# Turning the GRU state to node order with transposing DMAs, with tables of their own for the first and the last graphs

### What is the reference?

```
A = (adj != 0)
h = relu(layernorm(x))
for l in range(5):
    m   = h @ weight[l]
    agg = A^T m                        # over the nodes
    h   = gru_cell(agg, h, w_ih, w_hh, b_ih, b_hh)
out = x + h * mask
```

### What does the change do?

The state is split into two fp16 parts while it is still features x nodes (`h16`, kept where the candidate `n_t` was), and two transposing DMAs on SyncE's queue write them to `gn_hi` and `gn_lo`. This holds for the turns after steps 0 to 3 in graphs 0 to 6; the last graph, and the turn for the output after step 4, stay on TensorE. All order tables are rewritten and now name graphs by number: a head, a table for g = 1 to 5, and a tail for the last two graphs. In the head, graph 0's adjacency columns are issued ahead of the weights, the weight products (`fold`) come later, and TensorE runs 20 small products (`warm`) around the first gather.

```diff
 SP_HEAD = [
-    "front x 0, front weights, front cols 0, front cols 1, front x 1, front cols 2, front cols 3",
...
+    "0 x 0, 0 x 1, 0 cols 0, 0 cols 1, 0 cols 2, 0 cols 3, 0 cols 4, 0 cols 5, 0 cols 6, 0 cols 7",
+    "0 weights, 0 rows 0, 1 x 0, 1 x 1, 0 rows 1, 0 rows 2, 1 cols 0, 0 mask, 0 rows 3, 0 rows 4",
...
 PE_HEAD = [
-    "front eps 0, front fold 0, front fold 1, front fold 2, front gather 0 0 0",
...
+    "0 warm 0, 0 warm 1, 0 warm 2, 0 warm 3, 0 warm 4, 0 warm 5, 0 warm 6, 0 warm 7, 0 warm 8",
+    "0 warm 9, 0 warm 10, 0 warm 11, 0 warm 12, 0 eps 0, 0 gather 0 0 0, 0 warm 13, 0 warm 14",
+    "0 warm 15, 0 warm 16, 0 warm 17, 0 warm 18, 0 warm 19, 0 gather 0 0 1, 0 eps 1",
...
+        h16 = n_t.rearrange("p c n -> p (c n)").bitcast(F16).rearrange("p (c a n) -> p c a n", c=NC, a=2)
...
+            def turn_state(g, s, c):
+
+                if g == B - 1:
+                    return
+                sp.wait_ge(h16_lo_done, nth(h16_lo_done, g, 2 * s + c + 1))
+                for part, nodes in enumerate((gn_hi, gn_lo)):
+                    sp.dma_start(nodes[:, tiles(c), :], h16[:, c, part, :], transpose=True
+                                 ).then_inc(gn_in[c], 16)
...
-                pe.wait_ge(gn_lo_done, nth(gn_lo_done, g, 2 * s + part + 1))
+                if s == 0 or g == B - 1:
+                    pe.wait_ge(gn_lo_done, nth(gn_lo_done, g, 2 * s + part + 1))
+                else:
+                    pe.wait_ge(gn_in[part], nth(gn_in[part], g, 32 * s))
...
             def state_turn(g, s, c):
+                if s < L - 1 and g < B - 1:
+                    return
...
+            def keep_warm(f, k):
+
+                pe.matmul(bank[4][:, G3:G3 + P], ident[:, :], ident[:, :], start=True, stop=True)
...
             def nodes_hi(g, s, c):
+                if g < B - 1:
+                    act.wait_ge(h_new, nth(h_new, g, 2 + 2 * s + c + 1))
+                    act.activation(h16[:, c, 0, :], h[:, half(c)], ACT.Copy, scale=HSCALE
+                                   ).then_inc(h16_hi_done, 1)
+                    return
...
             def nodes_lo(g, s, c):
-                if s < L - 1:
+                if s < L - 1 and g < B - 1:
+                    dve.wait_ge(h16_hi_done, nth(h16_hi_done, g, 2 * s + c + 1))
+                    dve.scalar_tensor_tensor(h16[:, c, 1, :], h[:, half(c)], HSCALE, h16[:, c, 0, :],
+                                             ALU.mult, ALU.subtract).then_inc(h16_lo_done, 1)
+                elif s < L - 1:
```

More of the change, by code:

```diff
@@ L17 @@
 HSCALE = 1024.0
-AHEAD = {"last": -1, "gru": 0, "late": 0, "front": 1, "next": 2}
+MIDDLE = range(1, 6)
 SP_HEAD = [
-    "front x 0, front weights, front cols 0, front cols 1, front x 1, front cols 2, front cols 3",
[L24 to L27, removed]
[7 rows of a table added]
@@ L28 @@
 ]
 SP_ORDER = [
-    "front cols 7, last store 1, gru mask, front rows 5, next cols 0, next x 0, next x 1",
-    "next cols 1, front rows 6, front rows 7, next rows 0, next rows 1, next rows 2, next cols 2",
-    "next cols 3, next cols 4, next cols 5, next rows 3, gru store 0, next cols 6, next rows 4",
[4 rows of a table added]
+]
+SP_TAIL = [
[3 rows of a table added]
 ]
 PE_HEAD = [
-    "front eps 0, front fold 0, front fold 1, front fold 2, front gather 0 0 0",
[3 rows of a table removed]
-    "front fold 4, front mlp1 7, front hidT 0, front hidT 1, front hidT 2, front hidT 3",
@@ L42 @@
-    "front mlp2 0, front hidT 4, front mlpT 0, front hidT 5, front mlp2 1, front hidT 6",
-    "front mlpT 1, front hidT 7, front mlp2 2, front mlpT 2, front mlp2 3, front mlpT 3",
[8 rows of a table removed]
[33 rows of a table added]
 ]
 PE_ORDER = [
[25 rows of a table removed]
[20 rows of a table added]
+]
+PE_TAIL = [
[30 rows of a table added]
 ]
 ACT_HEAD = [
-    "front weights 0, front norm 0 0, front input 0 0, front norm 0 1, front input 0 1",
-    "front weights 1, front adj 0, front weights 2, front adj 1, front weights 3, front adj 2",
-    "front adj 3, front weights 4, front norm 0 2, front adj 4, front input 0 2, front adj 5",
@@ L86 @@
[L86 to L91, removed]
[4 rows of a table removed]
@@ L96 @@
[L96 to L100, removed]
[28 rows of a table added]
 ]
 ACT_ORDER = [
[3 rows of a table removed]
-    "front square 1, front square 2, front square 3, gru hT 0 1, front sigmoid 0, front sigmoid 1",
@@ L108 @@
-    "gru agg 1 0, front hidT 0, gru agg 1 1, front sigmoid 2, front sigmoid 3, front hidT 1",
[3 rows of a table removed]
-    "front hidT 4, front sigmoid 6, front sigmoid 7, gru hT 1 1, front hidT 5, front mlp2 2",
[8 rows of a table removed]
-    "next norm 0 1, front gather 2 0, front gather 2 1, next input 0 1, next adj 2",
-    "front conv 2 0, gru r 4 1, next adj 3, front conv 2 1, gru z 4 1, gru 1-z 4 1, next adj 4",
-    "gru n 4 1, next adj 5, front norm 4 0, front h0n 0",
[15 rows of a table added]
+]
+ACT_TAIL = [
[21 rows of a table added]
 ]
 DVE_HEAD = [
-    "front eps, front stats 0 0, front var 0 0, front stats 0 1, front var 0 1, front weights 0",
@@ L128 @@
-    "front weights 1, front biases, front adj 0, front weights 2, front stats 0 2, front adj 1",
-    "front var 0 2, front stats 0 3, front weights 3, front var 0 3, front input 0 0, front adj 2",
-    "front adj 3, front input 0 1, front adj 4, front input 0 2, front adj 5, front input 0 3",
-    "front weights 4, front adj 6, front adj 7, next stats 0 0, front edge 0, next var 0 0",
[3 rows of a table removed]
-    "front msq 1, front edge 3, front hidT 0, front rms 2, front hidT 1, front rms 3, front msq 2",
-    "front weights 6, front edge 4, front rms 4, front rms 5, front msq 3, front hidT 2",
@@ L137 @@
-    "front hidT 3, front edge 5, front mlpT 0, front rms 6, front rms 7, front stats 1 0",
-    "front var 1 0, front hidT 4, front hidT 5, front edge 6, front mlpT 1, front stats 1 1",
-    "front var 1 1, front stats 2 0, front var 2 0, front mlpT 2, front centre 0, front hidT 6",
-    "front hidT 7, front affine 0, front stats 1 2, front edge 7, front input 1 0",
-    "front stats 2 1, front var 1 2, front var 2 1, front centre 1, front mlpT 3, front stats 1 3",
-    "front var 1 3, front affine 1, next edge 0, front input 1 1, front stats 2 2, front var 2 2",
@@ L143 @@
-    "front centre 2, front turn1 0, front affine 2, next edge 1, front input 1 2, front stats 2 3",
-    "front var 2 3, front centre 3, front affine 3, front input 1 3, next edge 2, front turn1 1",
-    "front gather 1 0, next edge 3, front gather 1 1, front convT 1 0, front stats 3 0",
-    "front var 3 0, front stats 3 1, front var 3 1, front convT 1 1, front stats 3 2",
-    "front var 3 2, front stats 3 3, front input 2 0, front var 3 3, front input 2 1",
-    "front input 2 2, front input 2 3, next adj 0, next adj 1, next input 0 0, front gather 2 0",
@@ L149 @@
-    "front gather 2 1, next input 0 1, next adj 2, next adj 3, front convT 2 0, front convT 2 1",
-    "front stats 4 0, front var 4 0, front stats 4 1, next adj 4, front var 4 1, front stats 4 2",
-    "front var 4 2, front stats 4 3, front var 4 3, front h0n 0, front h0n 1",
[37 rows of a table added]
 ]
 DVE_ORDER = [
-    "front adj 5, last hT 4 1, front edge 4, late h0n 1, front adj 6, front adj 7, gru agg 0 0",
-    "front edge 5, gru agg 0 1, next stats 0 0, gru rhn 0 0, next var 0 0, next stats 0 1",
[3 rows of a table removed]
-    "gru hT 0 1, front rms 1, front msq 1, gru agg 1 0, front hidT 0, front rms 2, front rms 3",
@@ L161 @@
-    "gru agg 1 1, front mlp1 4, front hidT 1, gru rhn 1 0, gru narg 1 0, front mlp1 5, gru zn 1 0",
-    "gru h 1 0, front msq 2, front hidT 2, front rms 4, front rms 5, gru rhn 1 1, front hidT 3",
-    "front mlpT 0, gru hT 1 0, front mlp1 6, front mlp1 7, gru narg 1 1, front msq 3, gru zn 1 1",
-    "gru h 1 1, front rms 6, front hidT 4, front rms 7, gru hT 1 1, front hidT 5, front mlpT 1",
-    "front stats 1 0, front var 1 0, gru agg 2 0, gru agg 2 1, gru rhn 2 0, front hidT 6",
[13 rows of a table removed]
[19 rows of a table added]
+]
+DVE_TAIL = [
[24 rows of a table added]
@@ L179 @@
 ]
 POOL_HEAD = [
-    "front power 0 0, front power 0 1, front power 0 2, front power 0 3, next power 0 0",
-    "next power 0 1, front rms 0, front silu 0, front silu 1, front rms 1, front silu 2",
-    "front silu 3, front rms 2, front silu 4, front silu 5, front rms 3, front silu 6",
-    "front silu 7, front power 1 0, front skip 0, front power 1 1, front power 2 0, front skip 1",
-    "front power 1 2, front power 2 1, front skip 2, front power 1 3, front power 2 2",
-    "front skip 3, front power 2 3, front power 3 0, front power 3 1, front power 3 2",
@@ L188 @@
-    "front power 3 3, front power 4 0, front power 4 1, front power 4 2, front power 4 3",
[11 rows of a table added]
 ]
 POOL_ORDER = [
-    "late power 4 0, late power 4 1, gru split 0 0, gru split 0 1, gru zh 0 0, next power 0 0",
```

(54 more changed lines are left out.)

### Where does the old version spend its time?

How to read it: one execution, slowest core, us unless ns; L and a number is a source line. 1 busy time by engine, 2 the same in 40 slices (tenths; PEclk the granted TensorE clock), 3 DMA queues, 4 the chain that set the end, 5 groups by cost and what they waited for, 6 DMA issues and landing times.

```text
span 1218.3 us, 17133 instructions
## 1 busy us (share of the span) xinstructions
PE 1152.3 (95%) x5626; PEld 831.2 (68%) x5626; DVE 870.4 (71%) x2020; ACT 689.9 (57%) x1263; POOL 514.4 (42%) x522
## 2 busy tenths in 40 slices
PE   4677999999999999999999999999999999997997
PEld 3565666786777777777667767777777777675554
DVE  5876677677785887778876877858877777854445
ACT  5435465475655766475654756456654756544433
POOL 1441466315643356425653255423564147422332
PEclk9878999999999999999999999999999999998999
DMA  7332400045001620026000540017100330000000
GB/s 258 122 95 81 143 29 1 2 132 180 1 1 36 209 68 1 1 87 208 18 2 1 171 141 1 1 38 240 36 1 0 123 120 1 2 1 18 1 1 18
DMA packets 40055, 78.74 MB, mean 65 GB/s; under 512 B 4768, under 2 KB 23200, under 8 KB 39968
## 3 DMA queue, kind: packets, MB, share of 16 engines
q1 hardware_dynamic: 38864, 76.60, 19.4%
q10 hardware_dynamic: 1104, 1.05, 0.3%
HBM read 73.44 MB, written 4.19 MB: 64 GB/s over the span
## 4 chain that ended last, share of the span: by engine, by line
PE 86%; DVE 7%; ACT 3%; DMA 1%; issue 1%; POOL 1%; SPq 1%; DVEq 0%; ACTq 0%
PE bank L677 21%; PE bank L529 19%; PE bank L531 18%; PE bank L530 18%; PE bank L535 7%; PE bank L545 1%; DVE stats L945 1%; DVE gru_work L1082 1%; DMA adj_rows<-in_adjT_dram 1%; DVE adjT_lo L993 1%; DVE gn_lo L1094 1%; DVE gru_work L1075 1%; ACT gn_hi L902 1%; SPq L502 1%; DVE h L1089 1%
## 5 line engine op out<-in xcount | busy, mean ns | idle before, releaser
L677 PE MATMUL bank<-edges,gn_hi 128*128 128x512 fp8e4 x640 | 244.3, 382 | 3.8 <-DVE gn_lo L1094 3.8
L1184 POOL TENSOR_TENSOR gru_work<-gru_work,h 128x512 f32<-128x512 f32 x80 | 104.3, 1304 | 336.6 <-ACT gru_work L887 336.6
L677 PE MATMUL bank<-edges,gn_lo 128*128 128x512 fp8e4 x640 | 243.3, 380 | 0.0
L529 PE MATMUL bank<-adjT_hi,fn_hi 128*128 128x512 f32 x384 | 157.5, 410 | 3.5 <-DVE fn_lo L980 2.8
L1157 POOL TENSOR_TENSOR rstd<-vareps,neghalf 128x4 f32<-128x4 f32 (+1 forms) x90 | 92.1, 1023 | 156.4 <-DVE vareps L955 154.5
L531 PE MATMUL bank<-adjT_lo,fn_hi 128*128 128x512 f32 x384 | 152.3, 397 | 0.0
L530 PE MATMUL bank<-adjT_hi,fn_lo 128*128 128x512 f32 x384 | 152.3, 397 | 0.0
L677 PEld LDWEIGHTS bank<-edges,gn_hi 128*128 128x128 f16 x640 | 62.6, 98 | 88.0 <-issue 26.0
L1060 DVE SCALAR_TENSOR_TENSOR s_lo<-bank,s_hi 128x512 fp32r<-128x512 f32 x80 | 55.2, 690 | 91.8 <-ACT s_hi L876 91.8
L1192 POOL TENSOR_TENSOR h_lo<-h,h_hi 128x512 fp32r<-128x512 f32 x80 | 111.5, 1394 | 6.7
L529 PE MATMUL bank<-h_hi,w_hi 128*128 128x512 f32 x240 | 104.1, 434 | 6.4 <-DVE gn_lo L1094 4.1
(11 more groups left out here) (128 smaller groups left out, 2671.8 us busy)
## 6 DMA issues: line engine op xcount, KB each, us to landing
adj_rows<-in_adj_dram SPq DMA_DIRECT2D x64, 512.0 KB, 3.6
adj_cols<-in_adjT_dram SPq DMA_DIRECT2D x58, 512.0 KB, 3.6
xb<-in_x_dram SPq DMA_DIRECT2D x16, 256.0 KB, 5.3
out_dram<-xb SPq DMA_DIRECT2D x16, 256.0 KB, 4.1
hid<-in_adjT_dram SPq DMA_DIRECT2D x2, 512.0 KB, 8.6
gru_work<-in_W_dram ACTq DMA_DIRECT2D x2, 256.0 KB, 4.9
adj_rows<-in_adjT_dram SPq DMA_DIRECT2D x1, 512.0 KB, 7.6
sig_or_convT<-in_adjT_dram SPq DMA_DIRECT2D x1, 512.0 KB, 9.6
```

The lines of the kernel that those rows point to most:

```text
L529: pe.matmul(ps, wh, mh, start=start, stop=False)
L677: last = pe.matmul(P_S[c][:, :], piece[:, m, :], edges[:, g % 2, m, half(c)], start=(m == 0 and piece is gn_hi), stop=(m == KT - 1 and pie ...
L1184: pool.tensor_tensor(z_t[:, c, :], z_t[:, c, :], h[:, half(c)], ALU.mult).then_inc(old_part_done, 1)
```

### How fast was the old version?

| | us | share of the span |
|---|---|---|
| time, median of 3 | 1218.97 (1218.1 to 1220.31) | |
| profiled execution's own time | 1220.11 | |
| its span | 1218.3 | |
| TensorE matmuls busy | 1152.3 | 95% |
| VectorE busy | 870.4 | 71% |
| ScalarE busy | 689.9 | 57% |
| GpSimd busy | 514.4 | 42% |

### What did the forecast say?

The prediction took TensorE, busy 129.1 of 130 us in the middle, to bound the kernel: 1219 - 25 (transposes) + 3 (waits) - 5 (start) - 3 (tail) = 1189 us, range 1176 to 1206.

### What happened to the run time?

Slower: a run takes 1.7% more time than it did.

The changed kernel took 1241.22 us (median of 4, 1235.33 to 1242.88), the kernel before on the same chip 1219.38 us: 1.017 times as long, 95% interval 1.0148 to 1.0191. The profiled execution's own time is 1240.14 us, its span 1238.3 us, 20.0 us more than before.

What follows compares the result with a forecast made beforehand.

Steps and rivals of the forecast that it cites:

- What leaves TensorE there shortens the span: Graphs 0 to 6, turns of layers 1 to 4: removing 56 groups of four transposes, about 0.44 us each, saves 25 us.
- ScalarE and VectorE keep one instruction each per half: At each turn of a state half: no instructions added on these engines, only now ahead of the transfer; 0.6 + 0.7 us.
- It just fits: At the turns: arithmetic plus DMA takes 4.7 us plus queueing, against 5.1 us before; 3 us of waits given back.
- The ends: Start: columns ahead of weights and later folds gain 5 us; behind the last graph's dependencies, tail tables may gain 3 us.
- The rival: At 56 turns: slower or queued transposing DMAs make TensorE wait about 1 us each, 1242 us; slower by over 0.2%: chance 0.05.

### Why was the prediction wrong?

It said 1189 us, 25 us gained on TensorE, 3 given back, and 5 and 3 gained at the two ends. The kernel took 1241.2 us against 1219.4.

**Main cause.** Taking 56 groups of transposes off TensorE was worth little, and the way by DMA that replaced them cost more than that. With the transposes alone left out of the kernel before it took 1213.65 us, 5.6 less than before. With the state also split in SBUF it took 1221.5 (7.9 more), in the new order of work 1223.0 (1.5 more, its faster head included), and with the transposing DMAs waited for 1241.2: 18.2 more. One DMA for both parts, in place of two in series, gave 15.2 of these back (1226.1). The load on the queue was no part of it: with the DMAs issued and not waited for the kernel took 1224.4, without them 1223.0. The steps are medians of different runs, each good to 2 or 3 us, so the 1.5 us of the new order can't be told from nothing.

**"What leaves TensorE there shortens the span", 25 us: the step that failed.** TensorE was 99% busy in the middle, and the prediction took that for the only limit. With the transposes alone left out, its busy time between the first GRU gathers of graph 0 and graph 7 fell by 21.5 us, near enough the 25, but its idle time rose by 13.7 us there, nearly all in waits for the split of the state on VectorE (16.9 us between 140 and 1050 us, 3.6 before), which holds a bank that the gate products want. That bank is not the whole of it: in the new order, with neither turn and the bank free, TensorE idled for 42.8 us between the same two gathers, against 10.9 in the kernel before. The condition was written beside the step ("as long as nothing new makes it wait"), but the small idle time before only says that the other engines were just in time. It says nothing of how much sooner they could have been. A GRU step is a loop through TensorE, ScalarE, VectorE and GpSimd, and every engine has other work in its table between the links. In the run without the transposes 10.3 of the 16.9 us are one wait that comes once a graph: VectorE works without a break and reaches the split 2.25 us after its input is there, behind the next norm's statistics. Fewer transposes on TensorE don't shorten that. In the new order the largest of TensorE's waits without a turn (13.7 us between 140 and 1050 us) is of the same kind, for the VectorE instruction that the MLP's transposes need. Whether another order of VectorE's work would give the gain was not run.

**"ScalarE and VectorE keep one instruction each per half": the count was right, the price was not.** VectorE's split had one operand in PSUM and took 0.69 us. With both operands in SBUF it took 1.10 us in the mean in the order of before (0.84 in the new one), and up to 1.73 us where GpSimd was at work: every one of the 35 that took 1.0 us or more ended 0.55 us after a GpSimd instruction did. Moving the split cost 7.9 us in the order of before. The Trainium skill, page "SBUF — State Buffer", section "Who interferes with whom", states that a VectorE instruction with two SBUF inputs contends with a GpSimd instruction that reads SBUF, and that one with at most one SBUF input, outside VectorE's 2-port modes, does not; these durations agree with both halves. How the slow split reaches TensorE can be read in the trace: once a graph a split of 1.73 us, 1.04 us too long, holds up the VectorE instruction behind it, and TensorE waits 1.50 us for that one, 10.5 us over the seven graphs. The split's excess in these seven is 7.3 us. That the 7.9 us come from this alone is likely, not shown: the same edit also frees the bank that the turn held, and no run took away the contention by itself. In the new order, where the splits are less slow, the split from PSUM gave only 2.6 us (1220.4 against 1223.0), hardly more than the noise.

**"It just fits", 3 us given back: 18 were.** The prediction counted 1.3 us of arithmetic and one small transfer of 3.4 us, 4.7 us, as against the 5.1 us that the old turn took. Transfers turned out faster than it said (2.4 to 2.5 us). But there are two in series on one queue, and the first issue holds SyncE for 1.2 us before the second begins, so the second landed 3.75 us behind the split in the median, and not 3.4. With 0.6 and 0.7 us of arithmetic and 0.13 us from landing to gather that is 5.2 us, no longer under the 5.1 us of the old turn. And 11 of the 56 turns took 4.1 to 5.75 us behind the split; at these SyncE was held for up to 2.3 us by the first issue, or a landing took up to 4.2 us. TensorE waited 18 times, 17.0 us in all, with up to 3.2 us at once. Behind three of these waits (1.2, 1.6 and 3.2 us), and behind one of 2.75 us for VectorE, the granted clock was 1.2 GHz for a stretch. In the one behind the longest wait 8 matmuls took the time of 16, some 1.7 us lost. The same part of the kernel before has no such stretch, nor has the changed kernel without its DMAs. Between the first GRU gathers of graph 0 and graph 7 the latter was 15.4 us shorter: 9.4 us of idle time, and 6.0 us of busy time for as many matmuls. The Trainium skill, page "Advanced Engine Details and Errata", section "X-Bar Transpose (TRN2)", has it that such DMAs "are as fast as regular DMAs". For the landing the trace agrees: in the run with one DMA per half, 256 KB landed in 3.0 us, between the plain loads of that size (4.2 us) and the plain stores (2.4 us). SyncE's part differs: 1.2 us, against the 0.33 us of a plain load's issue.

**The ends.** The head was right: 5 us predicted, 6.0 measured between the start and the first GRU gather of graph 0. The tail was not: 3 us gained was predicted, and 0.8 us was lost from graph 7's first gather on.

**The rival.** The prediction's slow case gave 1242 us, by transposing DMAs that are slower than plain ones or queue behind the loads, and 1 us of waits at each of 56 turns. The time is the one measured (1241.2), but the mechanism is mostly not, so the match is luck: TensorE waited 18 times at 56 turns, 17 us in all; the DMAs landed quickly, and the loads on their queue held up nothing that a run shows; and the other half of the time came from the 25 us that were hardly there. Its chance, 0.05, was too low because it was asked to bear alone what two common effects did together.

**The new order** is no free gain: with the transposes left out and the split still from PSUM it took 1220.4 us against 1213.65 in the order of before, although its head is 5.9 us shorter, so what follows the head is some 13 us longer. What it buys is room for the transfer: the DMA turn in the order of before took 1412.4 us, and TensorE's turn in the new order 1324.8. Each order fits its own transport only. Still open is why moving five entries of the new tables costs another 31 us (1272.1), with TensorE's waits for the DMA up from 15.4 to 36.0 us.

### What carries over to other kernels?

Before counting work taken off the busiest engine as gain, leave only that work out and time it: here 21.5 us of busy time was worth 5.6 us, since VectorE, in the order of its own table, was nearly as late as TensorE. When a transfer replaces a product inside a loop, count its issues in series and compare the whole path with the slack of every turn, not of one; and put two small transfers that are waited for together into one. When an elementwise instruction's operand moves from PSUM to SBUF, look for what GpSimd does at that time.

### What did the runs show of the hardware?

- A transposing DMA of 128 KB holds SyncE for 1.20 or 1.27 us at its issue (medians; up to 2.28), and one of twice the size for 1.24 us, where a plain load of 512 KB takes 0.33 us. Fewer and larger ones are cheaper: one landed 3.07 us behind the split where the second of two landed 3.75 us behind it.
- The same `scalar_tensor_tensor` of 128x512 took 0.69 us with an operand in PSUM (never over 0.693), whatever GpSimd did, and 0.67 to 1.73 us with both in SBUF. All that took 1.0 us or more in the order of before ended 0.55 us after a GpSimd instruction.
- 112 transposing DMAs of 14.7 MB in all added nothing that can be told from the noise (1.4 us) while no gather waited for them.
- A wait of TensorE can cost more than its length: with the turn by DMA in the order of before, 143.9 us of waits came with 57.7 us more busy time for as many matmuls, at a mean granted clock of 0.94 instead of 1.00.
